# Focal attention: the weighted sums of a block's four heads are issued together, over four column groups, from eight probability buffers

### What does this kernel compute?

```python
def _L0_attn_b_ref(x, Wqkv, bqkv, Wproj, bproj, focal_alpha, focal_gamma):
    B, N, DIM, H = (2, 256, 128, 16)     # x comes with 8 sequences
    HD = DIM // H                        # 8
    ...
    attn = jnp.einsum('bhqd,bhkd->bhqk', q, k) * SCALE
    attn = jax.nn.softmax(attn, axis=-1)
    attn = jnp.power(attn, focal_gamma[0]) * focal_alpha[0]
    attn = attn / (attn.sum(axis=-1, keepdims=True) + 1e-06)
    out = jnp.einsum('bhqk,bhkd->bhqd', attn, v)
    out = out.transpose(0, 2, 1, 3).reshape(b, n, c)
    return out @ Wproj.T + bproj
```

### What was edited?

The probabilities get eight buffers in place of two. `weigh` is called once for a block, in the steps 4, 8, 12 and 16 in place of every step from 1 on; it waits for the probabilities of the block's fourth head and issues the matmuls of the four heads by key tile, so that four in a row go to four different groups of 32 columns. The number and the sizes of the matmuls stay. `av_done` counts blocks in place of heads; ScalarE waits for it once a block.

```diff
--- before.py
+++ after.py
@@ -1190,7 +1190,7 @@
         nmax_wide = c.sb("foc_nmax_wide", [P, TPB, NBLK, HPB, ROWS])
         z1, zpow = c.sb("foc_z1", [P, 2, HEADS, TPB]), c.sb("foc_zpow", [P, 2, HEADS, TPB])
         junk = c.sb("foc_junk", [P, 2, TPB, N])
-        prob = [c.sb(f"foc_prob{i}", [P, TPB, N]) for i in range(2)]
+        prob = [c.sb(f"foc_prob{i}", [P, TPB, N]) for i in range(2 * HPB)]
         oT = [c.sb(f"foc_oT{i}", [P, N]) for i in range(2)]
         o = c.sb("foc_o", [P, TPB, HEADS, VC])
         out, outT = c.sb("foc_out", [P, TPB, D]), c.sb("foc_outT", [P, N])
@@ -1297,17 +1297,17 @@
                                     q2[r:r + ROWS, blk, :], start=True, stop=True)
                 ins.then_inc(s2_done, 1)
 
-            def weigh(n, it, h):
-
-                blk, r = h // HPB, (h % HPB) * ROWS
-                if h == 0:
+            def weigh(n, it, blk):
+
+                if blk == 0:
                     pe.wait_ge(v_ready, nth(it, n, 1, 0))
-                if h % HPB == 0:
-                    pe.wait_ge(oT_ready, nth(it, n, NBLK, blk))
-                pe.wait_ge(prob_ready, nth(it, n, HEADS, h) + 2)
+                pe.wait_ge(oT_ready, nth(it, n, NBLK, blk))
+                pe.wait_ge(prob_ready, nth(it, n, HEADS, (blk + 1) * HPB - 1) + 2)
                 for t in range(TPB):
-                    ins = pe.matmul(o_bank(blk)[r:r + ROWS, 0:N], v[n % 2][:, t, h, :], prob[h % 2][:, t, :],
-                                    start=(t == 0), stop=(t == TPB - 1))
+                    for h in range(blk * HPB, (blk + 1) * HPB):
+                        r = (h % HPB) * ROWS
+                        ins = pe.matmul(o_bank(blk)[r:r + ROWS, 0:N], v[n % 2][:, t, h, :], prob[h % (2 * HPB)][:, t, :],
+                                        start=(t == 0), stop=(t == TPB - 1))
                 ins.then_inc(av_done, 1)
 
             def turn_o(n, it, blk):
@@ -1340,8 +1340,8 @@
                         first_scores(b + 1, it, s)
                     if now and s < HEADS:
                         second_scores(b, it, s)
-                    if now and s >= 1:
-                        weigh(b, it, s - 1)
+                    if now and s >= HPB and s % HPB == 0:
+                        weigh(b, it, s // HPB - 1)
                     if s == 0 and far:
                         project(b + 2, it)
                     if s == 2 and (now or last):
@@ -1378,8 +1378,9 @@
                 for h in range(HEADS):
                     if 0 <= b < B:
                         act.wait_ge(s2_done, nth(it, b, HEADS, h))
-                        act.wait_ge(av_done, nth(it, b, HEADS, h))
-                        act.activation(prob[h % 2][:, :, :].rearrange("p t n -> p (t n)"), s2_bank(h)[:, :], ACT.Exp,
+                        if h % HPB == 0:
+                            act.wait_ge(av_done, nth(it, b, NBLK, h // HPB))
+                        act.activation(prob[h % (2 * HPB)][:, :, :].rearrange("p t n -> p (t n)"), s2_bank(h)[:, :], ACT.Exp,
                                        scale=gamma[:, 0:1]).then_inc(prob_ready, 1)
                     if 0 <= b + 1 < B:
                         par = (b + 1) % 2
@@ -1486,7 +1487,7 @@
                 dve.sem_inc(proj_free, 1)
 
             def take_oT(n, it, blk):
-                dve.wait_ge(av_done, nth(it, n, HEADS, (blk + 1) * HPB - 1) + 2)
+                dve.wait_ge(av_done, nth(it, n, NBLK, blk) + 2)
                 dve.tensor_copy(oT[blk % 2][:, :], o_bank(blk)[:, 0:N]).then_inc(oT_ready, 1)
 
             def take_o(n, it, blk):
```

### What did one profiled run look like?

The page is one execution under the profiler, slowest core; times in us unless marked ns, Lnnn a source line. Parts: engine busy times, 40 slices in busy tenths (PEclk is TensorE's granted clock), DMA queues, the critical chain, the costliest instruction groups (busy, mean ns, idle before and its releaser), DMA issues. The chain is left out here.

```text
span 1546.0 us, 24022 instructions
## 1 busy us (share of the span) xinstructions
PE 1202.1 (78%) x6014; PEld 801.8 (52%) x6015; DVE 761.8 (49%) x2539; ACT 678.8 (44%) x1978; POOL 519.2 (34%) x765
## 2 busy tenths in 40 slices
PE   5459882699999993398735867499999999996774
PEld 2426561455555542265524655366666666654553
DVE  5662226556666636522267612454455444555422
ACT  5224331467777751143323423265545545562331
POOL 0016673012211110266600466232223322333564
PEclk9669995589999995599958779699999999996898
DMA  3301113000000004011122111200000000003013
GB/s 123 143 7 36 41 45 101 1 1 1 1 0 0 1 0 144 14 38 41 45 63 85 39 29 45 92 1 0 0 0 0 0 0 0 0 1 123 12 38 87
DMA packets 42356, 54.14 MB, mean 35 GB/s; under 512 B 7072, under 2 KB 36224, under 8 KB 41136
## 3 DMA queue, kind: packets, MB, share of 16 engines
q1 hardware_dynamic: 34096, 36.54, 7.0%
q0 software_dynamic: 8192, 16.79, 4.1%
HBM read 39.65 MB, written 13.66 MB: 34 GB/s over the span
## 5 line engine op out<-in xcount | busy, mean ns | idle before, releaser
L1660 POOL TENSOR_SCALAR rel_prob<-rel_prob,rel_rz 128x256 f32<-128x256 f32 x256 | 119.1, 478 | 273.8 <-DVE rel_rz L1828 273.2
L1777 ACT ACTIVATE rel_prob<-rel_prob,rel_nmax 128x256 f32<-128x256 f32 x256 | 128.0, 500 | 141.6 <-DVE rel_nmax L1819 141.6
L735 PE MATMUL bank<-moe_wu,moe_xgT 128*128 x512 | 180.6, 478 | 1.1 <-DVE moe_hidden L926 0.9
L926 DVE TENSOR_TENSOR moe_hidden<-bank,moe_silu 128x352 f32<-128x352 f32 (+1 forms) x128 | 62.4, 487 | 207.3 <-ACT moe_silu L800 197.1
L627 POOL DMA_INDIRECT moe_xg<-moe_tokens,moe_source_now x128 | 126.1, 985 | 101.3 <-POOL moe_source_now L624 98.6
L1819 DVE CUSTOM_DVE_ANT_0 rel_prob<-bank,rel_bias 128x256 f32<-128x256 f32 x256 | 98.1, 421 | 98.3 <-PE bank L1694 98.3
L1694 PE MATMUL bank<-rel_kT,rel_qT 64*128 64x256 f32 x512 | 144.3, 402 | 0.6 <-ACT rel_kT L1766 0.6
L635 POOL DMA_INDIRECT moe_results<-moe_y,moe_target_now x128 | 125.4, 979 | 41.7 <-issue 36.6
L1309 PE MATMUL bank<-foc_prob,foc_v 128*32 128x256 f32 x512 | 135.4, 391 | 1.7 <-ACT foc_prob L1382 1.7
L248 PE MATMUL bank<-identity,stream_n 128*128 128x128 f32 x128 | 34.8, 434 | 130.3 <-DVE stream_n L207 75.6
L1389 ACT ACTIVATE foc_junk<-bank,foc_nmax 128x256 f32<-128x256 f32 x256 | 118.5, 471 | 34.9 <-DVE foc_nmax L1463 34.4
(11 more groups left out here) (306 smaller groups left out, 2352.2 us busy)
## 6 DMA issues: line engine op xcount, KB each, us to landing
moe_back<-moe_results SPq DMA_DIRECT2D x24, 256.0 KB, 4.2
moe_wu<-in_ffn_up SPq DMA_DIRECT2D x2, 2816.0 KB, 9.7
moe_wu<-in_ffn_up SPq DMA_DIRECT2D x2, 2048.0 KB, 8.1
rel_flip<-rel_table SPq DMA_DIRECT2D x1, 3072.0 KB, 10.4
moe_wd<-in_ffn_down SPq DMA_DIRECT2D x2, 1536.0 KB, 13.7
moe_tokens<-stream_n SPq DMA_DIRECT2D x8, 256.0 KB, 8.5
moe_xg<-moe_tokens,moe_source_now POOLq DMA_INDIRECT x128, 2.7
moe_results<-moe_y,moe_target_now POOLq DMA_INDIRECT x128, 2.3
```

The costliest lines, as they stand in the source:

```text
L735: ins = pe.matmul(c.bank[2 * half + t % 2][:, 0:F], xgT[t % 2][:, :], w, start=True, stop=True)
L1660: ins = pool.tensor_scalar(prob[:, k, t, :], prob[:, k, t, :], rz[:, k, t:t + 1], 1.0, ALU.mult, ALU.mult)
L1777: ins = act.activation(prob[:, k, t, :], prob[:, k, t, :], ACT.Exp, bias=nmax[:, k, t:t + 1], scale=-1.0, accum_out=z[:, k, t:t + 1])
```

### How long did it take before?

| what | value |
|---|---|
| time, median of 3 runs | 1547.31 us (1546.33 to 1551.4) |
| span of the profiled execution | 1546.0 us |
| PE busy (TensorE matmul) | 1202.1 us, 78% |
| DVE busy (VectorE) | 761.8 us, 49% |
| ACT busy (ScalarE) | 678.8 us, 44% |
| L1309, weighted sums, PE | 512 records, 135.4 us busy, 314.1 to 579.4 us |
| L1382, exponential to the probabilities, ACT | 128 records, 87.9 us busy |
| L1389, exponential of the first scores, ACT | 256 records, 118.5 us busy |
| L1463, row maximum, DVE | 128 records, 88.5 us busy |

### What was predicted before the run?

TensorE was taken to bound the focal layer; overlapping weighted sums, with ScalarE as second wall and waits, would bring a sequence from 35 to 29 us, 48 us over eight sequences: 1499 us, range 1482 to 1520.

### What happened to the run time?

Change in run time: +1.2%.

The kernel became slower: 1567.68 us (1566.49 to 1574.92) against 1547.96 us (1546.33 to 1560.4), medians of seven runs each, ratio 1.0124 with a 95% interval of 1.0095 to 1.0152. The spans of the two profiled executions are 1569.5 and 1546.0 us.

The account below looks back on a forecast made before the run.

Parts of the forecast that it names:

- TensorE bounds the layer before: Focal layer: in a stretch of 35 us PE is busy for 34.17 us, ACT for 25.66 and DVE for 22.63.
- passes into different column groups overlap, at least by two: Focal layer's weighted sums: at least a factor of two, so 16.66 us of PE time a sequence falls by 8.3 us.
- ScalarE becomes the second wall: Focal layer: ScalarE has 25.66 us of its own a sequence, PE near 26, so the full 8.3 us can't be had.
- a sequence takes 29 us in place of 35: Focal layer: two engines near 26 us plus waits give 29 us, saving 6 us for each of eight sequences, 48 us.
- The sum: Focal layer, one sequence: half of 16.66 us of weighted sums saved leaves PE near 26 us; with waits, 29 us.
- ScalarE's step of 1.65 us: Focal layer: one ACT step from 435.06 to 436.71, the same 1.65 us as a head's step, read as ScalarE's limit.
- The strongest way to the other side: Focal layer: groups don't overlap, 32 blocks each wait about 0.7 us: 22 us more, 1569 us; chance of slower 0.03.
- nothing off this path is touched: Rest of the kernel: unchanged, beside the 48 us expected to be saved in the focal layer.

### Why was the prediction wrong?

The main cause of the measured outcome is TensorE's clock. Before, the focal layer kept it at its full 2.4 GHz, 1.00 in every steady sequence; with the weighted sums of four heads issued together it was granted 0.50, the 1.2 GHz level, for nearly the whole layer, in the seven distances between its eight sequences 0.50 to 0.59. The matmuls of the layer slowed (the first scores from 0.50 to 0.79 us), and a sequence took 38.2 us in place of 34.8, although four heads' sums now overlapped. That is 23.7 us over the layer in the profiled executions; the kernel went from 1547.96 to 1567.68 us. With the sums issued one head a step again and everything else of the change kept, the clock was 1.00 and the time 1546.05 us. With sixteen 128x128 matmuls of no use added to each sequence of the changed kernel, in bursts of four, the clock rose to between 0.74 and 0.95, and it took 1560.1 us: more work, less time. And one kernel, with a matmul added for each head, ran sequences of the same instructions in 61.30 us at clock 0.50 and in 35.44 us at 1.00.

- That TensorE bounds the layer before: right. PE was busy for 34.1 of 34.8 us, and ScalarE for 25.8.
- That passes into different column groups overlap, at least by two: right in kind, too careful in size. Four heads' sixteen records took 1.94 us at half clock, where four records, one head's, had taken 1.91 before; at full clock they took 1.07 us, and with all sixteen into one group 3.64 us. That is a factor of 3.4 to nearly 4, not 2. The Trainium skill, TensorE: Matmul & The Clock Gate, section "Measured speedup vs the span model", has 2.38 for three groups of 32 columns; no run here uses three.
- That ScalarE becomes the second wall, and a sequence takes 29 us in place of 35: this is the step that failed. The sum priced the rest of the sequence at the full clock, from rows in which TensorE was never short of work, and took that clock as given. But the same sum left TensorE about 26 us of work in a sequence of 29, with waits, where it had been busy for 34.1 of 34.8. In the changed kernel's trace it is at half clock nearly throughout and again the slower of the two (37.3 of 40.3 us busy, against 25.3 of ScalarE). Had the clock held, 29 us would have been about right: the sequence with mean clock 0.59 had 6.8 us at full clock, in which it did what takes 9.1 us at half, so all of it at full clock would take 40.2 x 6.8 / 9.1 = 30 us, and by the one at 0.54 about 29. That is an estimate; no run held the full clock without added work. The terms behind the 29 us were off all the same: at full clock the sums of a sequence shrink by some 11 us (from 15.7 to four times 1.07), not by 8.3, and ScalarE's step of 1.65 us, read as a sign of its own limit, held a wait of 0.66 us for TensorE's second scores, so that it showed TensorE's pace.
- The strongest way to the other side, that four groups don't overlap and each block waits for its fourth exponential, 1569 us: the time is close to the measured one, the reason is not, so the agreement is luck. The groups do overlap. The waits were there, 13.9 us in PE, but with the sums put one step later, where PE waited 7.2 us for them, the kernel took 1580.24 us and the clock stayed near 0.50. The fall of the clock was in neither forecast.
- That nothing off this path is touched: right for the buffers (1546.05 us with them and the release by block alone), and the 23.7 us of the layer cover the 23.5 us between the profiled spans.

How much of the clock's fall is due to the overlap and how much to the pauses of grouping? With the four heads grouped but all in one column group, so that nothing overlaps, the clock was 0.79 to 0.87 over the steady sequences, which took 41.8 to 46.0 us. With the overlap prevented by a wait between heads instead, it was 0.77 to 0.84. So grouping alone, with pauses of up to 1.4 us ahead of the sums, loses part of the clock; with the overlap on top, which takes away the larger part of the sums' 15.7 us a sequence (16 heads at 0.98 us), it is near 0.50. The overlap itself still pays: 38.2 us a sequence with it against 41.8 to 46.0 without. What makes the clock fall or rise at a given moment stays open. In the changed kernel it fell once behind pauses of only 0.19 and 0.20 us, and without overlap it was still full right behind one of 0.94 us. With one added matmul a head PE was busy for 60.43 of 61.30 us and still had 0.50, and for 34.42 of 35.44 us at 1.00. The Trainium skill, TensorE: Matmul & The Clock Gate, section "What's actually happening", says that "the default state is throttled, and activity releases the throttle". The bursts, which brought the clock from 0.50 to 0.59 up to 0.74 to 0.95, agree with it; the busy sequence at 0.50 shows that busy time as the profile counts it does not tell which state one gets.

### What carries over to other kernels?

A change that takes work from a full TensorE can take its clock too: where the sum leaves TensorE idle for part of the time, price the rest at the half-clock durations as a second case, and forecast between the two. Here the two cases are about 30 us (the estimate above) and 40.2 us for a sequence, and 38.2 was measured. The half-clock durations stood in the trace of the kernel before, in the layer's first steps (0.79 us for the first scores and 1.91 us for a head's sums, against 0.50 and 1.05). When such a change has run, read the granted clock by sequence before any wait, and before calling a record slow: a duration compared across clocks says nothing of the edit. And here matmuls with weights of 32 columns overlapped over the column groups when they merely stood next to each other, in all three orders that were tried.

### What did the runs show of the hardware that was not expected?

- The order of issue did not matter to the overlap: a block's sixteen records took 1.94 us alternating over four groups, 1.95 over two at a time, and 1.96 with each head's four records in a row (all at half clock). Only with all sixteen in one group did they take 3.64 us at full clock, and 6.35 mostly at half.
- A wait of TensorE for its own previous matmul was cheap: with three such waits in a block the sums took 4.37 us at full clock, against 3.64 for sixteen records in one group without waits, about 0.24 us a wait. What made that kernel take 1642.37 us was mostly the clock, at which other blocks' sums took 5.9 to 6.8 us.
- The granted clock was not set by the instructions alone: sequences of the same instructions in one execution ran at 0.50 and at 1.00, and the four executions of that kernel took 1571.47 to 1690.29 us.
- The busy share did not tell the clock: TensorE was busy for 60.43 of 61.30 us in a sequence at 0.50 and for 34.42 of 35.44 us in one at 1.00.
